# Attention with the exponentials as the stationary operand of the value product

**Profiler page.** One profiled execution on the slowest core, in us unless ns is written; L12 is line 12 of the kernel. 1 busy time (PEld: TensorE's weight loads), 2 busy tenths in 40 slices (PEclk: granted clock), 3 DMA queues, 4 the chain that ended last, 5 costly groups with the idle time before them and its releaser, 6 DMA issues.

```text
span 2684.6 us, 38100 instructions; the slowest of 8 cores (2670.3 to 2684.6 us)
## 1 busy us (share of the span) xinstructions
PE 2536.1 (94%) x13350; PEld 1113.9 (41%) x13350; DVE 1551.0 (58%) x2029; ACT 914.1 (34%) x1122; POOL 258.6 (10%) x268
## 2 busy tenths in 40 slices
PE   2899997999999999999999999998999999988898
PEld 2455544544444444444444444443333233322443
DVE  4455556573654736547365463775767777766512
ACT  5455552400000000000000000014667778775665
POOL 0000000000000000000000000002111111112700
PEclk9999997999999999999999999998999999999999
DMA  5131143493773827639186481913121121122412
GB/s 146 17 52 21 21 68 126 75 153 56 125 126 54 152 46 134 118 63 155 34 143 109 71 152 29 156 34 132 51 65 53 25 59 55 44 44 72 94 40 87
DMA packets 50053, 218.66 MB, mean 81 GB/s; under 512 B 15616, under 2 KB 15760, under 8 KB 31696
## 3 DMA queue, kind: packets, MB, share of 16 engines
q0 software_dynamic: 24192, 156.30, 34.2%
q1 hardware_dynamic: 24960, 59.83, 6.6%
q10 hardware_dynamic: 720, 0.09, 0.0%
HBM read 359.64 MB, written 12.85 MB: 139 GB/s over the span
## 4 chain that ended last, share of the span: by engine, by line
PE 85%; DVE 5%; ACT 3%; issue 3%; DMA 2%; DVEq 1%; SPq 0%; ACTq 0%
PE pY L994 11%; PE pG L994 11%; PE pR L994 11%; PE pY L975 6%; PE pR L975 6%; PE pG L975 5%; PE pR L522 4%; PE pY L1269 3%; PE pS L1211 3%; PE pT L1211 3%; PE pY L1271 3%; PE pR L528 3%; PE pY L1500 2%; PE pR L1252 2%; PE pG L1252 2%
## 5 line engine op out<-in xcount | busy, mean ns | idle before, releaser
L1304 DVE TENSOR_TENSOR eS<-eS,toep 128x1024 bf16<-128x1024 bf16 (+2 forms) x456 | 336.3, 751 | 131.7 <-ACT eS L1281 130.5
L994 PE MATMUL pY<-wout,win 128*128 128x512 bf16 x1368 | 324.0, 380 | 1.1 <-DVE xres L948 1.1
L994 PE MATMUL pG<-wout,win 128*128 128x512 bf16 x1368 | 324.0, 380 | 0.0
L994 PE MATMUL pR<-wout,win 128*128 128x512 bf16 x1360 | 321.3, 379 | 0.0
L1281 ACT ACTIVATE eS<-pR 128x1024 bf16<-128x1024 f32 (+2 forms) x228 | 223.4, 980 | 82.8 <-PE pR L1252 82.0
L1281 ACT ACTIVATE eS<-pG 128x1024 bf16<-128x1024 f32 (+3 forms) x228 | 227.7, 999 | 66.1 <-PE pG L1252 65.9
L1097 DVE TENSOR_TENSOR wacc<-pG,wacc 128x1024 f32<-128x1024 f32 x128 | 156.7, 1225 | 99.4 <-PE pG L994 99.3
L1097 DVE TENSOR_TENSOR wacc<-pR,wacc 128x1024 f32<-128x1024 f32 x128 | 156.8, 1225 | 88.8 <-PE pR L994 88.2
L1269 PE MATMUL pY<-eS,vt 128*65 128x512 bf16 (+2 forms) x456 | 175.1, 384 | 33.8 <-DVE stB L1318 18.2
L1097 DVE TENSOR_TENSOR wacc<-pY,wacc 128x1024 f32<-128x1024 f32 x128 | 156.7, 1225 | 82.3 <-PE pY L994 82.1
L994 PEld LDWEIGHTS pY<-wout,win 128*128 128x128 bf16 x1368 | 134.0, 98 | 163.2 <-issue 3.0
(11 more groups left out here) (229 smaller groups left out, 3247.8 us busy)
## 6 DMA issues: line engine op xcount, KB each, us to landing
win<-w_in POOLq DMA_DIRECT2D x64, 1024.0 KB, 10.3
wout<-w_outT POOLq DMA_DIRECT2D x64, 1024.0 KB, 15.0
toep<-toep SPq DMA_DIRECT2D x8, 1984.0 KB, 9.6
xs<-x SPq DMA_DIRECT2D x16, 512.0 KB, 5.0
xres<-x SPq DMA_DIRECT2D x4, 2048.0 KB, 20.1
invb<-inv SPq DMA_DIRECT2D x64, 128.0 KB, 2.9
out<-xres SPq DMA_DIRECT2D x16, 512.0 KB, 2.6
ipw<-ipw POOLq DMA_DIRECT2D x24, 256.0 KB, 3.9
```

The lines of the kernel that those rows point to most:

```text
L994: ins = pe.matmul(acc[n % 3][:, nh * 512:(nh + 1) * 512], win[c % 3][:, a, dt * 128:(dt + 1) * 128], wout[c % 3][:, a, nh * 512:(nh + 1) * ...
L1304: dve.tensor_tensor(es, es, toep[:, p % 2, :, off + lo:off + hi], ALU.mult).then_inc(sc_al, 1)
```

**Starting point.**

| | us |
|---|---|
| timed runs, median of 2 (lowest, highest) | 2942.1 (2813.79, 3070.42) |
| profiled execution, its own time | 2686.13 |
| span of the profiled execution (slowest core) | 2684.6 |
| TensorE matmul busy | 2536.1 (94%) |
| VectorE busy | 1551.0 (58%) |
| ScalarE busy | 914.1 (34%) |
| GpSimd busy | 258.6 (10%) |
| multiplication by the bias table, VectorE, 456 times | 336.3, 751 ns each |
| exponentials, ScalarE, 456 times | 451.1, 980 and 999 ns each |
| value product, TensorE, 912 multiplies | 346.8, 384 and 377 ns each |

**Reference program.**

```python
qkv = (x @ Wqkv + bqkv).reshape(B, L, 3, n_heads, head_dim)
q, k, v = (qkv[:, :, 0], qkv[:, :, 1], qkv[:, :, 2])
scores = jnp.einsum('bqhd,bkhd->bhqk', q, k) / math.sqrt(head_dim)
bias = -jnp.abs(pos[None, :] - pos[:, None]).astype(jnp.float32)
scores = scores + slopes[None, :, None, None] * bias[None, None]
...  # softmax over k, weighted sum of v, output projection Wout, bout
```

**Modification.** V is projected with tokens in partitions (four times 128 columns into one bank), so it needs no transposes; its bias is added after the division. In the value product a 128x128 block of `eS` is the stationary operand and 65 columns of V (64 features and a one) stream, so that queries lie in partitions of `pY`, with their denominator beside them. At a unit's end VectorE takes the reciprocal of the denominators and multiplies `pY` by it into `on`; TensorE transposes `on` through the ring of `pT` and `pS` (kind "o"), and VectorE writes `OT` from there. The DRAM transfers of the denominators, the copies to `stA` and `stB`, and the multiplications on GpSimd are gone.

```diff
 # projection pieces, pe_ring_piece
+            if kind == "o":
+                u = 4 * p + b
+                pe.wait_ge(u_ev, u + 1)
+                for a in range(4):
                     ins = pe.transpose(ps[:, :].bitcast(BF16)[:, a * 128:(a + 1) * 128],
-                                       OT[:, p, c0:c0 + 128], ident[:])
+                                       on[:, u % 2, a * 128:(a + 1) * 128], ident[:])
+            elif kind == "v":
+                c0 = (4 * b + k) * 128
+                for a in range(8):
+                    ins = pe.matmul(ps[:, k * 128:(k + 1) * 128], lnT[:, a, c0:c0 + 128],
+                                    wq[:, p % 2, a, 256:384],
+                                    start=(a == 0), stop=(a == 7))
...
 # value product, pe_attention
-                    pe.matmul(pY[0:65, lo:hi], vt[:, p % 2, kt, 0:65], eS[:, j % 4, lo:hi],
-                              start=first, stop=last, skip_group_check=True)
-                    pe.matmul(pY[:, 512 + lo:512 + hi], vt[:, p % 2, kt, 64:192],
-                              eS[:, j % 4, 512 + lo:512 + hi], start=first, stop=last,
-                              skip_group_check=True).then_inc(pv_mm, 1)
+                    for h in range(2):
+                        for c in range(lo, hi, 128):
+                            ins = pe.matmul(pY[:, h * 512 + c:h * 512 + c + 65],
+                                            eS[:, j % 4, h * 512 + c:h * 512 + c + 128],
+                                            vt[:, p % 2, kt, h, 0:65],
+                                            start=(first and c == 0), stop=last,
+                                            skip_group_check=True)
+                    ins.then_inc(pv_mm, 1)
...
 # unit's end
-        def dve_inverse(dve, u):
-            dve.wait_ge(dn_ld, 16 * (u + 1))
-            dve.reciprocal(rct[:, u % 2, :], dent[:, u % 2, :]).then_inc(rc_set, 1)
+        def dve_unit_end(dve, u):
+            if u >= 2:
+                dve.wait_ge(q_mm, RINGI[((u - 2) // 4, "o", (u - 2) % 4)] + 1)
+            acc4 = pY[:, :].rearrange("p (h q c) -> p h q c", h=2, q=4)
+            dve.reciprocal(rct[:, u % 2, :].rearrange("p (h q) -> p h q", h=2),
+                           acc4[:, :, :, 64])
+            dve.drain()
+            dve.tensor_tensor(
+                on[:, u % 2, :].rearrange("p (q h c) -> p h q c", q=4, h=2),
+                acc4[:, :, :, 0:64],
+                rct[:, u % 2, :].rearrange("p (h q) -> p h q", h=2)[:, :, :, None]
+                .broadcast_to([128, 2, 4, 64]), ALU.mult).then_inc(u_ev, 1)
...
-                    dve.tensor_copy(stA[0:65, u % 2, :], pY[0:65, 0:512])
-                    dve.tensor_copy(stB[:, u % 2, :], pY[:, 512:1024]).then_inc(u_ev, 1)
+                    dve_unit_end(dve, u)
...
 # sp_attention: the four transfers of each unit
-                sp.dma_start(out=den_dram[u, 0:1, :], in_=stA[64:65, u % 2, :]
-                             ).then_inc(dn_st, 16)
...
 # pool_attention
-                pool.tensor_tensor(OT[0:64, p, sl], stA[0:64, u % 2, :],
-                                   invb[0:64, u % 2, :], ALU.mult)
...
```

More of the change, by code:

```diff
@@ L231, with ring_fill @@
     U_LAST[4 * _p + _qc] = _i
[L234 to L244, removed]
+QKV_UNITS = (("q", 0), ("k", 0), ("k", 1), ("v", 0), ("v", 1), ("k", 2), ("k", 3),
+             ("v", 2), ("v", 3), ("q", 1), ("q", 2), ("q", 3))
+def ring_fill():
+    table = [[] for _ in range(NSTEP + 12)]
     for p in range(NPAIR - 1):
@@ L253, in qkv_fill @@
             table[shares[n * len(shares) // len(pieces)]].append(piece)
-    return table
-QKV_FILL = qkv_fill()
+    out = [[] for _ in table]
+    due = {U_LAST[u] + 5: u for u in range(32)}
+    waiting, half = [], False
+    for i, pieces in enumerate(table):
+        if i in due:
+            waiting.append(due[i])
+        if waiting and not half and not pieces:
+            u = waiting.pop(0)
+            out[i].append((u // 4, "o", u % 4, 3))
+        for piece in pieces:
+            if waiting and piece[3] == 0:
+                u = waiting.pop(0)
+                out[i].append((u // 4, "o", u % 4, 3))
+            out[i].append(piece)
+            half = piece[3] != 3
+    assert not waiting
+    order = [(0, kind, b) for kind, b in QKV_UNITS]
+    order += [piece[:3] for pieces in out for piece in pieces if piece[3] == 3]
+    return out, {key: r for r, key in enumerate(order)}
+RING_FILL, RINGI = ring_fill()
+QKV_DONE = [RINGI[(p,) + QKV_UNITS[-1]] + 1 for p in range(NPAIR)]
 def ffn_aux():
@@ L284 @@
 FFN_AUX, AUXI = ffn_aux()
-R_STEP = {min(U_LAST[u] + 9, U_LAST[u + 1] + 1): u for u in range(31)}
 def build_program():
@@ L298, in build_program @@
         W[name] = nc.dram_tensor(name, shape, F32, kind="ExternalInput").ap()
-    den_dram = nc.dram_tensor("den", [32, 2, 512], F32, kind="Internal").ap()
-    inv_dram = nc.dram_tensor("inv", [32, 2, 512], F32, kind="Internal").ap()
     spill = nc.dram_tensor("spill", [128, NT, 1024], F32, kind="Internal").ap()
@@ L1159, in build_program @@
         qk = P.sb_at("qk", [128, 2, 2, T], BF16, DY + 32 * KB)
-        vt = P.sb_at("vt", [128, 2, 16, 192], BF16, DY + 48 * KB)
+        vt = P.sb_at("vt", [128, 2, 16, 2, 66], BF16, DY + 48 * KB)
         eS = P.sb_at("eS", [128, 4, 1024], BF16, DY + 60 * KB)
@@ L1163, in build_program @@
         wo = P.sb_at("wo", [128, 8, 1024], BF16, DY + 68 * KB)
-        stA = P.sb_at("stA", [128, 2, 512], F32, DY + 84 * KB)
-        stB = P.sb_at("stB", [128, 2, 512], F32, DY + 88 * KB)
-        invb = P.sb_at("invb", [128, 2, 512], F32, DY + 92 * KB)
+        on = P.sb_at("on", [128, 2, 512], BF16, DY + 88 * KB)
         lq = Region(P, DY + 96 * KB, 6 * KB)
-        dent = lq("dent", [128, 2, 8], F32)
         rct = lq("rct", [128, 2, 8], F32)
@@ L1182, in build_program @@
         sc_mm, sc_ex, sc_al, pv_mm = sem("sc_mm"), sem("sc_ex"), sem("sc_al"), sem("pv_mm")
-        u_ev, dn_st, dn_ld, rc_set = sem("u_ev"), sem("dn_st"), sem("dn_ld"), sem("rc_set")
-        rc_st, u_nm = sem("rc_st"), sem("u_nm")
-        ib_ld = [sem("ib_ld%d" % i) for i in range(2)]
+        u_ev = sem("u_ev")
         w_mm, w_res = sem("w_mm"), sem("w_res")
@@ L1190, in build_program, with pe_ring_piece @@
         o_st = sem("o_st")
-        NU = len(QKV_UNITS)
-        def pe_qkv_piece(pe, p, kind, b, k):
-            r = qkv_index(p, kind, b)
+        def pe_ring_piece(pe, p, kind, b, k):
+            r = RINGI[(p, kind, b)]
             ps = pring[r % 2]
-            if k == 0:
+            if k == 0 or kind == "o":
                 if r >= 2:
                     pe.wait_ge(q_ev, r - 1)
-                if kind == "t":
-                    pe.wait_ge(q_ev, qkv_index(p, "v", 2 * b + 1) + 1)
-                elif r % NU == 0:
+                if (kind, b) == QKV_UNITS[0]:
                     pe.wait_ge(wq_ld[p % 2], 16 * (p // 2 + 1))
-            for a in (2 * k, 2 * k + 1):
-                if kind == "t":
-                    c0 = (b * 8 + a) * 128
+            if kind == "o":
+                u = 4 * p + b
+                pe.wait_ge(u_ev, u + 1)
+                for a in range(4):
                     ins = pe.transpose(ps[:, :].bitcast(BF16)[:, a * 128:(a + 1) * 128],
-                                       OT[:, p, c0:c0 + 128], ident[:])
-                else:
-                    w0 = "qkv".index(kind) * 128
+                                       on[:, u % 2, a * 128:(a + 1) * 128], ident[:])
[5 more added lines that the diff above has]
+                                    start=(a == 0), stop=(a == 7))
+            else:
+                w0 = "qk".index(kind) * 128
+                for a in (2 * k, 2 * k + 1):
                     ins = pe.matmul(ps[:, :], wq[:, p % 2, a, w0:w0 + 128],
@@ L1215, in pe_qkv_piece, with dve_ring_evac @@
                 ins.then_inc(q_mm, 1)
-        def dve_qkv_evac(dve, p, kind, b):
-            r = qkv_index(p, kind, b)
+        def dve_ring_evac(dve, p, kind, b):
+            r = RINGI[(p, kind, b)]
             ps = pring[r % 2]
@@ L1228, in dve_qkv_evac @@
             elif kind == "v":
-                ins = dve.tensor_scalar_add(OT[:, p, sl], ps[:, :], bqkv[:, 16 + p:17 + p])
-            else:
[L1231 to L1234, removed]
+                ins = dve.tensor_copy(
+                    vt[:, p % 2, 4 * b:4 * b + 4, :, 0:64],
+                    ps[:, :].rearrange("p (t h c) -> p t h c", t=4, h=2))
+            else:
+                ins = dve.tensor_scalar_add(OT[:, p, sl], ps[:, :].bitcast(BF16)[:, 0:512],
+                                            bqkv[:, 16 + p:17 + p])
             ins.then_inc(q_ev, 1)
@@ L1241, in pe_attention @@
                 for k in range(4):
-                    pe_qkv_piece(pe, 0, kind, b, k)
-            for i in range(NSTEP + 3):
+                    pe_ring_piece(pe, 0, kind, b, k)
+            for i in range(NSTEP + 12):
                 if i < NSTEP:
@@ L1246, in pe_attention @@
```

(52 more changed lines are left out.)

**Predicted.** TensorE was taken to bound the attention; 50 us from steps, 10 us from denominator waits and 8 us from the closing stretch made 68 us off 2686 us: 2618 us, predicted as 2620 us, range 2570 to 2860 us.

**Effect.** Change in run time: -2.5%.

The kernel after takes 2618.34 us (median of 11 executions, lowest 2614.98) against 2686.64 us (median of 10): 0.9746 of the time before, 95% interval 0.9735 to 0.9757, so 68.3 us less. The profiled execution took 2616.61 us, its slowest core 2615.0 us.

The account below looks back on a forecast made before the run.

Parts of the forecast that it names:

- Eight short multiplies at about 28 ns each, loads hidden, 0.2 us saved a step: Value product: eight 65-column multiplies take 0.22 us instead of about 0.43 us, saving 0.2 us of TensorE per step.
- The rival by which the kernel would have become slower: Value product: eight unhidden loads of about 0.1 us make 0.8 us a step, about 2830 us; slower by over 2%: 0.11.
- 1.1 us a step in place of 0.99 us, because three engines are evenly loaded: Attention steps: TensorE needs 0.99 us, VectorE and ScalarE 0.97 us each, so 1.1 us expected, a gain of 0.13 us.
- The output transposes replace those of V, both counted as nothing: Projections and unit ends: 128-column V multiplies stream as many columns, output transposes replace V's; no time credited or charged.
- The denominators' trip through DRAM, 10 us: Unit ends: the trip stops VectorE for up to 2.91 us; 10 us credited for the units where it does.
- The last 64 steps hang on ScalarE and gain nothing: Last 64 of 456 steps: no projection, bound by ScalarE, so only 390 steps were credited with a gain.
- 8 us of idle time after the last unit: Closing stretch after the last unit: TensorE idles some 10 us, of which 8 us should go.
- 18 us for the waits and the closing stretch together: Unit ends and closing stretch: 10 us for the denominators' waits and 8 us of TensorE idle time.
- 50 us for the exchange: Value product in attention: 390 steps gaining 0.13 us each give 50 us.

**Why the time was forecast, and which steps failed.**

The kernel after takes 2618.3 us where 2686.6 us had been measured before and 2620 us forecast. The main cause is the one that the forecast named: TensorE bounds the attention, and the exchange of the operands cuts the columns that it streams in a step of the value product from 1024 to 520. When the new kernel streams 126 columns in each multiply instead of 65 it takes 2666.7 us, 48 us more (one execution), and a pair of heads with projections goes from 72.0 back to 81.2 us. That the total came within 2 us is luck: errors on either side cancel, and several terms were wrong.

- **Eight short multiplies at about 28 ns each, loads hidden, 0.2 us saved a step.** Right in kind, small in error: they start 32 ns apart and TensorE is busy 0.18 us less a step. The rival by which the kernel would have become slower, eight loads that are not hidden, did not come about. The Trainium skill, "TensorE: Matmul & The Clock Gate", section "Back-to-back issue gap", has two figures that would part the cases: about 81 ns a multiply for a sustained stream of loads and multiplies at 128 columns, and columns / 2.4 + 2.5 ns for the isolated gap. The traces agree with the second, loads included: 126 columns go (0.60 - 0.22) / 7 = 54 ns apart, 65 columns 32 ns. They do not bear out the first: 128 columns with own weights, in the projection of V, go 57 ns apart.
- **1.1 us a step in place of 0.99 us, because three engines are evenly loaded.** The step came out at 72.0 / 64 = 1.12 us, but not for this reason. With the same work and only the output transposes issued some steps later, the step takes 66.8 / 64 = 1.04 us and the kernel 2587.0 us (the difference is the wait of the next point), with the engines just as busy (TensorE 65.7, ScalarE 61.5, VectorE 55.1 us of the 66.8). Nor were the three even: VectorE came to 0.86 us a step, not 0.97 us. Its multiplication by the bias table takes 690 ns in the new kernel, 814 ns in the same pair before, where multiplications on GpSimd that the change removes held it up (rows in the last section).
- **The output transposes replace those of V, both counted as nothing.** This is the step that failed. V projected with tokens in partitions, and nothing else, takes 11.3 us off the kernel before. The outputs' transposes and their evacuation add 36.6 us: without them the new kernel takes 2581.8 us. Some 30 us of that are a wait, as the run with the transposes issued later shows. The projections go by turns through two PSUM banks; four transposes put between two projection units (a unit fills a bank once) shift the turn, so that the next unit needs the bank that has just been filled, and TensorE stands until VectorE has emptied it, 4.7 us in a pair and 26.5 us over all pairs, of which 1.0 us is left when they are issued later. The Trainium skill, "Perfetto Trace Analysis", section "Matmuls" under "Optimizing Tensor Performance", has the rule behind this: "Independent matmul groups should rotate through different PSUM banks so the ACT/DVE evacuation of one overlaps the next group's matmuls". The trace agrees: where the rotation is broken, the evacuation (0.68 to 0.75 us on VectorE, which first finishes a multiplication by the bias table) is waited for.
- **The denominators' trip through DRAM, 10 us.** Taken away alone it gives 29.1 us. VectorE stood before a transfer three times, for 14.4 us in all, and the three pairs of heads where it did got 22 us shorter without it: what follows in VectorE's order, the multiplication by the bias table, feeds TensorE, which in the last pair waited 7.2 us for it and then 0.5 us. The other 7 us are spread over pairs without a stop; 4.7 us of them are TensorE's wait for VectorE's copies of the finished value product `pY` (7.9 us before, 3.2 us without the trip).
- **The last 64 steps hang on ScalarE and gain nothing.** They went from 81.6 to 67.2 us. Without the trip through DRAM alone they take 69.7 us: in the kernel before, 12 us of them hung on that trip, and ScalarE was busy for 60.7 of 81.6 us only.
- **8 us of idle time after the last unit.** There was none to be had. The stretch read for it, 2380 to 2420 us, lies inside the last pair of heads: the pairs of the attention end at 2458 us and not near 2400 us. From the last exponential to the output projection it was 3.3 us before and is 3.1 us after. The idle time that was read is the last pair's own, and that pair got 11.9 us shorter without the DRAM trip alone.

Taken in turn: 37 us for that projection of V and no DRAM trip (2649.0 us), 67 us more for the exchange without the way of the outputs (2581.8 us; the copies and GpSimd's multiplications go with it), 37 us given back by that way (2618.3 us). The forecast had 18 us for the waits and the closing stretch together, 50 us for the exchange and nothing for the rest. The parts depend on their order: in the finished kernel the columns alone are worth 48 us, because with the bank waits in place TensorE cannot use all the time that it saves.

**What to carry to other kernels.**

Where TensorE is the bound, count the columns that stream, not the multiplies: the operand with the narrow free side should move, even if each multiply then needs its own weights. Before adding a short piece to a rotation of two buffers, write down which buffer each following piece gets and how many steps ago it was filled; here the place of four transposes was worth some 30 us, their work 5 to 9 us. A wait on an engine that is not the bound is to be priced by what stands behind it in that engine's order, and a stretch of idle time by the stage that it really lies in.

**What the runs showed of the hardware.**

Multiplies with their own 128x128 weights kept nearly the pace of their columns: eight of 126, 65 and 33 columns took 0.60, 0.42 and 0.35 us, so below 65 columns little was gained. 128-column multiplies with own weights each (the projection of V with tokens in partitions, 0.62 us for eight, one passing in 0.22 us) went 57 ns apart, nearly as fast by the column as 512-column ones (0.22 us).

The last pair, where TensorE has no projections to do, ran at a mean granted clock of 0.87 (parts at 1.2 GHz) in the kernel after, of 1.00 (2.4 GHz throughout) when 126 columns were streamed, and of 0.53 (nearly all at 1.2 GHz) with 33. It took 67.2, 64.7 and 67.7 us: the run that gave TensorE more to do there was the quickest, and the one at half the clock in nearly the whole stretch took only 3 us longer than it, with ScalarE busy for 62 of the 67.7 us. The window with 33 columns (stretch, length, busy us and count of PE, PEld, DVE, ACT, POOL, granted clock, DMA share, GB/s):

```profile
2316.13:2383.78 67.65, 59.61 (x659) 28.92 (x658) 48.44 (x77) 62.17 (x65) 0.00 (x0) 0.53 0.16 31
```

VectorE's multiplication by the bias table is held up when it starts while GpSimd multiplies. In the kernel before (start, us, engine, line, operation):

```profile
2195.08 0.69 DVE L1304 TENSOR_TENSOR eS<-eS,toep 128x1024 bf16<-128x1024 bf16 x1 [0.22 <-ACT eS L1281]
2195.19 1.71 POOL L1383 TENSOR_TENSOR OT<-stA,invb 64x512 bf16<-64x512 f32 x1 [15.31 <-DMA invb<-inv]
2196.33 1.11 DVE L1304 TENSOR_TENSOR eS<-eS,toep 128x1024 bf16<-128x1024 bf16 x1 [0.56 <-ACT eS L1281]
2196.95 1.62 POOL L1385 TENSOR_TENSOR OT<-stB,invb 64x512 bf16<-64x512 f32 x1
2197.63 1.50 DVE L1304 TENSOR_TENSOR eS<-eS,toep 128x1024 bf16<-128x1024 bf16 x1 [0.18 <-ACT eS L1281]
```

Two of these multiplications take 1.11 and 1.50 us and end about 0.55 us after GpSimd's. The 411 of full size took 781 ns in the mean, and 690 ns in the kernel after, where GpSimd multiplies nothing; VectorE was busy with them for 316.0 and 280.8 us.
